# Graph network in one kernel: the dense stage with longer lags, shared roots, six PSUM banks for y and less filler

**Profiler page.** The page is one execution under the profiler, slowest core; times in us unless marked ns, Lnnn a source line. Parts: engine busy times, 40 slices in busy tenths (PEclk is TensorE's granted clock), DMA queues, the critical chain, the costliest instruction groups (busy, mean ns, idle before and its releaser), DMA issues. The chain is left out here.

```text
span 6081.5 us, 114524 instructions
## 1 busy us (share of the span) xinstructions
PE 4529.4 (74%) x21763; PEld 2859.5 (47%) x21763; DVE 4323.0 (71%) x14291; ACT 3401.7 (56%) x8530; POOL 3418.3 (56%) x3543
## 2 busy tenths in 40 slices
PE   5777888888799999799999788878888884222222
PEld 1223555555444444455555566656656663222221
DVE  6887888888788888788888688878876663222222
ACT  4665666666699999566666455555545551111110
POOL 5742444444354443344443566566657776777777
PEclk9999999999999999899999788878879885555555
DMA  2321222222243343455555577666657773222222
GB/s 68 78 52 49 79 81 79 84 79 79 78 95 94 94 94 89 101 146 146 145 144 139 155 196 197 174 158 163 161 146 184 183 187 80 61 65 66 66 65 57
DMA packets 1150781, 677.51 MB, mean 111 GB/s; under 512 B 904341, under 2 KB 1102753, under 8 KB 1150664
## 3 DMA queue, kind: packets, MB, share of 16 engines
q1 hardware_dynamic: 1037704, 527.27, 31.9%
q0 software_dynamic: 112960, 148.99, 12.0%
HBM read 445.59 MB, written 232.61 MB: 112 GB/s over the span
## 5 line engine op out<-in xcount | busy, mean ns | idle before, releaser
L753 POOL DMA_INDIRECT xs<-t,idx x1176 | 1124.2, 956 | 901.7 <-DMA idx<-at 532.3
L1243 PE MATMUL bank<-ident,msg 128*96 128x128 f32 (+1 forms) x1568 | 300.2, 325 | 878.5 <-ACT msg L1041 776.3
L753 POOL DMA_INDIRECT xs<-c,idx x784 | 765.8, 977 | 293.3 <-issue 235.2
L1041 ACT ACTIVATE msg<-xs,now 128x96 f32<-128x96 f32 x784 | 229.2, 363 | 1079.5 <-DMA xs<-c,idx 597.8
L1090 PE MATMUL bank<-cols,before 128*128 128x384 f32 x1756 | 723.3, 513 | 17.3 <-DVE wu_out L1383 14.1
L753 POOL DMA_INDIRECT got<-info_d,idx x392 | 377.0, 962 | 593.6 <-DMA found<-got 491.4
L1243 PEld LDWEIGHTS bank<-ident,msg 128*96 128x96 f32 (+1 forms) x1568 | 212.1, 159 | 1037.9 <-ACT msg L1041 658.5
L1254 PE MATMUL bank<-w,aggT 96*128 96x96 f32 (+1 forms) x3136 | 549.8, 334 | 109.6 <-DVE aggT L1544 109.5
L1719 DVE SCALAR_TENSOR_TENSOR y<-bank,now,rows 128x96 f32<-128x96 f32 x392 | 97.2, 311 | 720.1 <-PE bank L1254 720.1
L753 POOL DMA_INDIRECT xd<-in_x_dram,idx x392 | 373.4, 953 | 404.0 <-DVE xn L1614 233.3
L1254 PEld LDWEIGHTS bank<-w,aggT 96*128 96x128 f32 (+1 forms) x3136 | 514.4, 249 | 138.0 <-issue 95.1
(11 more groups left out here) (236 smaller groups left out, 11119.6 us busy)
## 6 DMA issues: line engine op xcount, KB each, us to landing
t<-xn SPq DMA_DIRECT2D x294, 192.0 KB, 2.4
xd<-t SPq DMA_DIRECT2D x294, 192.0 KB, 3.6
goes<-goes_d SPq DMA_DIRECT2D x392, 128.0 KB
xd<-in_x_dram SPq DMA_DIRECT2D x196, 192.0 KB, 2.4
t<-xo SPq DMA_DIRECT2D x196, 192.0 KB, 3.6
hd<-t SPq DMA_DIRECT2D x196, 192.0 KB
hs<-t SPq DMA_DIRECT2D x196, 192.0 KB
c<-xn SPq DMA_DIRECT2D x196, 192.0 KB
```

The lines of the kernel that those rows point to most:

```text
L753: nc.gpsimd.indirect_dma_start(out=into, out_offset=None, in_=table, in_offset=bass.IndirectOffsetOnAxis(ap=indices, axis=0)).then_inc(don ...
L1243: ins = nc.tensor.transpose(bank[g.at(2)][0:m, c * P:(c + 1) * P], msg[:, g.at(2), c, 0:m], ident[:])
```

**Old kernel.**

| | before |
|---|---|
| median of 3 runs | 6082.27 us (6078.02 to 6088.73) |
| profiled execution | 6083.69 us, span 6081.5 us |
| PE busy in the span | 4529.4 us (74%) |
| DVE busy | 4323.0 us (71%) |
| ACT busy | 3401.7 us (56%) |
| 600 to 1600 us: PE / DVE / ACT / POOL busy | 852.03 / 811.78 / 686.40 / 445.51 us |
| 600 to 1600 us: DMA share, granted clock | 0.29, 0.99 |

**Task.**

```python
h = jnp.maximum(_layernorm(x), 0.0)                      # all 100000 nodes
x = x + _L0_gnn_ref(h, ...)

def _L0_gnn_ref(x, ...):
    ...                                                  # messages of the edges, summed by dst
    combined = jnp.concatenate([x, aggregated], axis=-1) # aggregated is zero without edges
    update = _gelu(combined @ uW1 + ub1) @ uW2 + ub2
    h = x + update
    mu = jnp.mean(h, axis=-1, keepdims=True)
    var = jnp.mean(jnp.square(h - mu), axis=-1, keepdims=True)
    return (h - mu) * jax.lax.rsqrt(var + 1e-05) * ln_g + ln_b
```

**Modification.** The stages of the dense stage get longer lags and another order; the roots of three groups are taken in one set of steps over 24 columns; y goes round six PSUM banks in place of two; the residual x is loaded again into the six slots of `xo` and `oo`, and the buffer of the first load is free once x is normalized; the filler runs once a round, into bank 1, in place of twice, into bank 7. The unrolled part ahead of the loop grows from 18 to 24 rounds.

```diff
-DENSE_FIRST = 18
+DENSE_FIRST = 24
...
+        dense_res = [xo[:, 0, :, :], xo[:, 1, :, :], xo[:, 2, :, :], oo[:, 0, :, :], oo[:, 1, :, :], oo[:, 2, :, :]]
...
+            def dense_res_load(g):
+                need(sp, dn["xr"], g.j - 5)
+                sp.sem_inc(sp_turn, 1)
+                sp.dma_start(dense_res[g.at(6)], node_view(a["x"], node_start(g.j))).then_inc(dn["x_again"][g.at(6)].sem, 16)
+
             def dense_load(g):
-                need(sp, dn["xr"], g.j - 5)
+                need(sp, dn["norm"], g.j - 5)
...
-            pipelined(sp, NG, [(info_idx, 0), (dense_load, 1), (late_rows, 0), (info_keep, 6), (dense_store_x1, 8)], DENSE_FIRST)
+            pipelined(sp, NG, [(info_idx, 0), (dense_load, 1), (late_rows, 0), (info_keep, 6), (dense_res_load, 8), (dense_store_x1, 14)], DENSE_FIRST)
...
             def norm1(g):
-                need(act, dn["root"], ROOT * (g.j + 1))
+                col = g.c % GT * G
+                need(act, dn["root"], ROOT * (g.use(GT) + 1))
                 need(act, dn["t1"], g.j - 2)
...
             def norm_y(g):
-                standard(dn, g, tok(bank[2 + 4 * g.at(2)]), 2, 1)
+                col = g.c % GT * G
+                need(act, dn["root"], ROOT * (g.use(GT) + 3))
+                need(act, dn["yx"], g.j - 1)
+                for c in range(G):
+                    ins = nc.scalar.activation(yg[:, g.at(2), c, :], tok(bank[2 + g.at(6)])[:, c, :], ACT.Identity,
+                                               bias=nmr_d[:, half(g), 1, col + c:col + c + 1],
+                                               scale=rstd_d[:, half(g), 1, col + c:col + c + 1])
+                ins.then_inc(dn["norm_y"].sem, 1)
...
-            pipelined(act, NG, [(gelu1, 1), (norm1, 0), (norm_y, 2), (evac1, 0)])
+            pipelined(act, NG, [(norm1, 3), (gelu1, 4), (norm_y, 9), (evac1, 3)])
...
             def out1(g):
                 need(pe, dn["g1"], g.j + 1)
-                need(pe, dn["norm_y"], g.j - 1)
+                need(pe, dn["norm_y"], g.j - 5)
                 for c in range(G):
-                    to, e = tok(bank[2 + 4 * g.at(2)])[:, c, :], slice(c * P, (c + 1) * P)
+                    to, e = tok(bank[2 + g.at(6)])[:, c, :], slice(c * P, (c + 1) * P)
...
-            pipelined(pe, NG, [(out1, 1), (dense_busy, 0), (tr1, 0), (dense_busy, 0), (z1, 0)])
+            def dense_busy(g):
+                nc.tensor.matmul(bank[1][:, 0:BUSY], before[:], steady[:, 0:BUSY], start=True, stop=True)
+
+            pipelined(pe, NG, [(tr1, 3), (out1, 4), (dense_busy, 4), (z1, 3)])
...
             def plus_x(g):
                 need(dve, dn["x_out"][g.at(6)], freed(g, 6))
                 dve.sem_inc(dve_turn, 1)
+                need(dve, dn["x_again"][g.at(6)], landed(g, 6))
+                dve.sem_inc(dve_turn, 1)
                 need(dve, dn["yx"], g.j + 1)
-                nc.vector.tensor_tensor(xn[:, g.at(6), :, :], yx[:], xd[:, g.at(6), :, :], ALU.add)\
+                nc.vector.tensor_tensor(xn[:, g.at(6), :, :], yx[:], dense_res[g.at(6)], ALU.add)\
                     .then_inc(dn["xr"].sem, 1)
...
+            def dense_roots(g):
+
+                if g.c % GT == GT - 1:
+                    b, w = half(g), 2 * GT * G
+                    state = upto(g, NG, (dn["norm"], g.j - 5), (dn["norm_y"], g.j - 11), (dn["mx"], g.j + 1), (dn["my"], g.j - 5))
+                    roots(mv_d[:, b, :, :, :].rearrange("p q c f -> p (q c) f"),
+                          scratch(w) + (rstd_d[:, b, :, :].rearrange("p q c -> p (q c)"),
+                                        nmr_d[:, b, :, :].rearrange("p q c -> p (q c)")),
+                          state, dn["root"], ROOT * g.use(GT))
 
             dve.wait_ge(info_out, 16)
-            pipelined(dve, NG, [(times_g(dn), 4), (plus_x, 4), (plus_b, 4), (mom_x, 0), (mom_y, 2),
-                                (roots_of(dn, dense_state, kinds=2), 0, NG + 2)])
+            pipelined(dve, NG, [(times_g(dn), 11), (plus_x, 11), (plus_b, 11), (mom_x, 0), (mom_y, 5),
+                                (dense_roots, 0, (NG + GT - 1) // GT * GT + 6)], DENSE_FIRST)
```

More of the change, by code:

```diff
@@ L243, in build @@
         mv = sb("mv", [P, 3, 3, G, 3])
[L244 to L248, removed]
+        var = sb("var", [P, 6 * G])
+        guess = sb("guess", [P, 6 * G])
+        sq = sb("sq", [P, 2, 6 * G])
+        res = sb("res", [P, 2, 6 * G])
+        root1 = sb("root1", [P, 6 * G])
         rstd = sb("rstd", [P, 3, 3, G])
@@ L254, in build @@
         node_nmr = sb("node_nmr", [P, 2, 2 * G])
+        mv_d = sb("mv_d", [P, 2, 2, GT * G, 3])
+        rstd_d = sb("rstd_d", [P, 2, 2, GT * G])
+        nmr_d = sb("nmr_d", [P, 2, 2, GT * G])
         mv_c = sb("mv_c", [P, 2, GT * G, 3])
@@ L364, in build @@
         dn = Phase(NG, dict(norm=1, mx=1, my=1, t1=1, r1=1, z1=1, g1=1, u1=1, yx=1, xr=1, x1=1, norm_y=1),
-                   dict(x_in=(6, 1, 1), x_out=(6, 1, 1), idx_in=(2, 1, GT),
+                   dict(x_in=(6, 1, 1), x_again=(6, 1, 1), x_out=(6, 1, 1), idx_in=(2, 1, GT),
                         got=(2, GI * GT, GT), kept=(2, 1, GT)))
@@ L888, in norm1 @@
             def norm1(g):
-                need(act, dn["root"], ROOT * (g.j + 1))
+                col = g.c % GT * G
+                need(act, dn["root"], ROOT * (g.use(GT) + 1))
                 need(act, dn["t1"], g.j - 2)
-                normed(hd[:, g.at(3), :, :], xd[:, g.at(6), :, :], g.at(3), 0).then_inc(dn["norm"].sem, 1)
+                for c in range(G):
+                    ins = nc.scalar.activation(hd[:, g.at(3), c, :], xd[:, g.at(6), c, :], ACT.Relu,
+                                               bias=nmr_d[:, half(g), 0, col + c:col + c + 1],
+                                               scale=rstd_d[:, half(g), 0, col + c:col + c + 1])
+                ins.then_inc(dn["norm"].sem, 1)
             def node_norm(g):
@@ L1090, in keep_busy @@
                 nc.tensor.matmul(bank[7][:, 0:columns], before[:], steady[:, 0:columns], start=True, stop=True)
-            def dense_busy(g):
-                keep_busy(BUSY)
             def tr1(g):
@@ L1281, in _ @@
             nc.vector.memset(mv_c[:], 1.0)
+            nc.vector.memset(mv_d[:], 1.0)
             nc.vector.memset(aggT[:, 2, :], 0.0).then_inc(const_step, 1)
@@ L1425, in roots, with scratch @@
                     .then_inc(count.sem, 1)
-            steps = (var[:], guess[:], (sq[:, 0, :], sq[:, 1, :]), (res[:, 0, :], res[:, 1, :]), root1[:])
+            def scratch(w):
+                return (var[:, 0:w], guess[:, 0:w], (sq[:, 0, 0:w], sq[:, 1, 0:w]), (res[:, 0, 0:w], res[:, 1, 0:w]), root1[:, 0:w])
+            steps = scratch(GT * G)
             def roots_of(ph, ready, of_last=False, kinds=3):
@@ L1459, in mom_x @@
                 dve.sem_inc(dve_turn, 1)
-                pair_stats(xd[:, g.at(6), :, :], mv[:, g.at(3), 0, :, :]).then_inc(dn["mx"].sem, 1)
+                col = g.c % GT * G
+                pair_stats(xd[:, g.at(6), :, :], mv_d[:, half(g), 0, col:col + G, :]).then_inc(dn["mx"].sem, 1)
             def mom_y(g):
@@ L1464, in mom_y @@
                 dve.sem_inc(dve_turn, 1)
-                pair_stats(tok(bank[2 + 4 * g.at(2)]), mv[:, g.shift(2).at(3), 1, :, :]).then_inc(dn["my"].sem, 1)
+                col = g.c % GT * G
+                pair_stats(tok(bank[2 + g.at(6)]), mv_d[:, half(g), 1, col:col + G, :]).then_inc(dn["my"].sem, 1)
             def times_g(ph):
@@ L1507, in node_finish @@
                     .then_inc(nd["x1"].sem, 1)
-            def dense_state(g):
-                return upto(g, NG, (dn["norm"], g.j - 2), (dn["norm_y"], g.j - 4), (dn["mx"], g.j + 1), (dn["my"], g.j - 1))
+            def dense_roots(g):
[6 more added lines that the diff above has]
+                          state, dn["root"], ROOT * g.use(GT))
             dve.wait_ge(info_out, 16)
-            pipelined(dve, NG, [(times_g(dn), 4), (plus_x, 4), (plus_b, 4), (mom_x, 0), (mom_y, 2),
-                                (roots_of(dn, dense_state, kinds=2), 0, NG + 2)])
+            pipelined(dve, NG, [(times_g(dn), 11), (plus_x, 11), (plus_b, 11), (mom_x, 0), (mom_y, 5),
+                                (dense_roots, 0, (NG + GT - 1) // GT * GT + 6)], DENSE_FIRST)
             for s in range(6):
```

**Estimate beforehand.** The prediction took a ring through TensorE and ScalarE as the limit: 1.86 + 0.84 + 1.13 + 0.74 = 4.57 us, 4.65 with jitter, saving 225 us in 196 rounds, less 15 us given back: 5,875 us, range 5,835 to 5,945.

**Outcome.** Change in run time: -4.1%.

The changed kernel takes 5833.77 us, the median of 4 runs (5826.76 to 5840.26), against 6084.47 us (6078.02 to 6088.73, 4 runs) before: ratio 0.9589, 95% interval 0.9572 to 0.9605, 250.7 us less. Its profiled execution has a span of 5825.0 us, 256.5 less than the profiled one before.

A forecast was written before the change was run, and what follows sets the result against it.

The forecast's parts named there:

- the ring: Dense stage, TensorE and ScalarE: steps from one out1 to the next, 5.69 us before, 4.57 us after the change.
- jitter: Dense stage: allowance that takes the round from the summed 4.57 us to an estimated 4.65 us.
- The rounds were to save 225 us: Dense stage: 1.15 us saved in each of 196 rounds, 225 us.
- the ends: First round waiting for three loads and longer drain of the dense stage: an estimated 15 us given back.
- the filler: TensorE, dense stage: one filler remains between out1 and z1, taken as 0.84 us of the ring.
- z1 to Gelu: Dense stage ring: from the start of z1 to the start of Gelu, taken as 1.13 us.
- Gelu with its hand-over to out1: Dense stage ring: Gelu on ScalarE and the hand-over to TensorE's out1, taken as 0.74 us.
- the shared roots: VectorE, dense stage: root steps fall to a third, taking 1.2 us off 4.7 and leaving 3.5 us a round.
- ScalarE, at 3.9 us a round: Dense stage: ScalarE, busy 4.0 us a round before, allows the shorter ring; deeper lags take its waits off it.
- DMA share: Dense stage: the second load of x adds 192 KB a round to a share of 0.29; the ring stays the limit.
- What follows the stage: Part of the kernel after the dense stage: nothing changes there.
- The slower way: Dense stage: less filler drops TensorE's clock to 1.2 GHz, 3.8 us more a round, near 6,600 us; slower overall 0.05.

**Why the prediction was right in its mechanism and short in size.**

**What brought the gain.** The rounds of the dense stage shrank from 5.79 to 4.44 us because the transposes and their eviction left the ring between TensorE and ScalarE, and with them went the need for a second filler. With the old order of TensorE and both fillers put back, and all else of the change kept, the kernel took 6158.09 us: none of the 251 us was left. ScalarE kept its new order in that run, which made Gelu start 0.15 us later behind z1; that is too little to hide a gain of 1.35 us a round. With TensorE's new order and both fillers the kernel took 5958.48, about half of the gain; leaving out one filler brought the other half.

**The ring.** The prediction took a ring as the limit, steps that wait for one another in a circle so that their sum is the round: out1, filler, z1 and Gelu, with the transposes of the next group inside Gelu's time. The trace after shows just that: between 600 and 1360 us out1 waits for Gelu in 161 of 172 rounds, some 0.41 us each, z1 no longer waits for the eviction, and the transposes run while Gelu does.

**The step that failed: the size of the ring.** The prediction summed 1.86 + 0.84 + 1.13 + 0.74 = 4.57 us and added 0.08 for jitter, 4.65; measured were 1.85 + 0.68 + 1.06 + 0.81 = 4.40 in a round near 1,005 us and 4.44 on the mean. The rounds were to save 225 us and saved 264.0, 39 more, which is nearly the whole distance between the 210 us forecast and the 251 measured; the ends gave back 7.5 us in place of 15, and the medians lie 5.8 us less apart than the profiled spans. The time fell 1.2 us below the range. The largest error is the filler: its row lasts 0.84 us, but the next product starts 0.68 us behind its start when nothing holds it up, as the rows of a product overlap their followers'. With a second filler put in the ring the kernel took 124.7 us more, 0.64 us a round, close to that distance and far from 0.84. The kernel before showed both distances. Its first filler starts at 1007.28 us and the transposes behind it at 1007.96, 0.68 us later. From its second filler to z1 it is 0.85 us, but only because z1's weights waited there for the eviction:

```profile
1008.39 0.81 PE L1090 MATMUL bank<-cols,before 128*128 128x384 f32 x2
...
1008.59 0.59 ACT L919 ACTIVATE hdT<-bank 96x512 f32<-96x512 f32 x1 [0.59 <-PE bank L1099]
...
1009.24 0.24 PEld L1084 LDWEIGHTS bank<-hdT,uw 96*96 96x96 f32 x2 [0.65 <-ACT hdT L919]
```

The rest: z1 to Gelu was 1.06 in place of 1.13, with z1's record 1.02 us long in place of 1.10; z1's first weights are now loaded while the filler runs (load at 1006.51, z1 at 1006.83), which is the likely reason. The Trainium skill, in "TensorE: Matmul & The Clock Gate", Part 2, says that TensorE can pull weight loads ahead of products in flight; the trace agrees, with z1's load 0.32 us ahead of z1 while the filler runs. The jitter was half of what was allowed. Gelu with its hand-over to out1 was 0.07 us longer; why stays open.

**VectorE and ScalarE.** The prediction held that the shared roots take VectorE from 4.7 to 3.5 us a round, below the ring. It came to 3.37 (580.34 us in 172 rounds), and this was needed: with eleven root steps in every round the kernel took 5982.85 us, 149 more, because the normalization of x then waits for the roots and the clock falls to 0.90. ScalarE, at 3.9 us a round, left the ring free, as forecast: Gelu waited for z1 in 161 of 172 rounds.

**DMA and the ends.** The second load and the shorter round raised the DMA share from 0.29 to 0.52. VectorE waited 76.6 us for loads of x between 600 and 1360 us, but TensorE waited only 6.5 us for the normalization behind them. Fill and drain grew by 11.4 us, against 15 estimated. What follows the stage was 3.9 us shorter, against no change forecast.

**The slower way.** The prediction named a fall of the clock for lack of filler, near 6,600 us, and held it unlikely because TensorE would be idle under half a microsecond a round. Ahead of out1 it was idle 0.41 us, and the granted clock of the stage stayed at 0.99. The reason was not tested by itself, and the kernel before, with 0.77 to 0.93 us ahead of out1, was granted 0.99 too. The fall itself is real: the same cut of the filler in the kernel before, whose TensorE then waits 0.68 us for the eviction and 0.77 for Gelu, gave 0.58 and 6683.39 us. What the prediction did not see is that the second filler of the kernel before cost its ring nothing and held the clock; leaving it out gains only once the transposes and their eviction are out of the ring.

**Left open.** The six banks and the second load of x were not tried by themselves, as the longer lags need them; nor were the longer lags and ScalarE's new order. Whether the changed kernel keeps its clock with no filler at all was not tried.

**What to carry to other kernels.**

Find the ring that sets the round and sum it by distances between starts, never by durations of overlapping rows; where a start was held up by a wait in the kernel before, the distance there is that wait's and not the product's. Work that stands in the ring only by its place in an engine's order (here transposes and their eviction) can go into a wait for another engine, if the lags are long enough and the engine that feeds it has room; TensorE's and ScalarE's new order alone took 6528.04 us, in one run, against 6080.96. Before a filler is cut, look whether the waits that it covered are gone: in the tight order the cut was worth 125 us, in the loose one it cost 595.

**What the runs showed of the hardware that was not expected.**

Leaving out one filler product a round, in time in which TensorE only waits, took the granted clock of the stage from 0.99 to 0.58 and the kernel from 6088.09 to 6683.39 us; putting such a filler back into the old order of the changed kernel took it from 0.57 to 0.96 and from 6729.34 to 6158.09 us. In the run with the roots in every round the clock stood between, at 0.90 over the stage, where the transposes' products waited for the normalization of x 25 times between 600 and 1300 us, up to 2.9 us, and in most rounds not at all.
